# A two-layer gated cross-attention and mixture-of-experts kernel: layer 0's expert results stored block by block and gathered by token

## The chip, the core and the metric

The kernel runs on one core of a Trainium2 chip. The metric is the time on the device of one execution, in microseconds. Shown are the times of three executions and, apart from them, one profiled execution, from which every row below is taken. The engines are called PE (TensorE, its weight loads PEld), DVE (VectorE), ACT (ScalarE), POOL (GpSimd) and SP (SyncE). In this kernel SP only starts transfers; POOL computes and also starts the transfers that address rows by an index.

## The reference

There are 32 sequences of 128 tokens of width 128 (4,096 tokens, 32 token tiles), a context of 77 rows for each sequence, and two layers:

```python
x = x + tanh(g_xattn[0]) * cross_attention_0(layernorm(x), ctx)   # 8 heads
x = x + tanh(g_ffn[0])   * experts_0(layernorm(x))
x = x + tanh(g_xattn[1]) * cross_attention_1(layernorm(x), ctx)   # 16 heads
x = x + tanh(g_ffn[1])   * experts_1(layernorm(x))

# experts: of 8, the two best by a router; the result of a token is
y = w_1 * expert[e_1](token) + w_2 * expert[e_2](token)
# layer 0: (silu(token @ Wl1[:, :256] + b) * (token @ Wl1[:, 256:] + b)) @ Wl2 + bl2
# layer 1: gelu(token @ w1) @ w2
```

The router decides from the data which two experts a token goes to, so that the rows of one expert aren't known before the kernel runs.

## The kernel before

A function `order()` yields one list of steps, the plan. Each engine's program walks that list and issues its own share of every step; within an engine the order is fixed, and semaphores do the rest. The plan has four phases, which overlap by a few steps: attention of layer 0 (to about 260 us), experts of layer 0 (to about 410 us), attention of layer 1 (64 half-steps, to about 645 us), experts of layer 1 (to the end).

**Experts.** The 32 token tiles are dealt with in two halves of 16 tiles. A routed token's normalized row, `xm`, is 144 numbers wide: 128 values, and in the columns D and D+1 its place and its first expert. POOL writes each row twice, by an indirect DMA, into `x_rows`, where the rows of one expert stand together (kind `scatter`, L1686). Each half then has 39 blocks of 128 rows, every block with rows of one expert, so that layer 0 has 78 blocks. For a block:

- SP fetches its 128 rows ten steps ahead (`x_norm` or `x_far`, L694), a plain DMA of 72 KB.
- DVE works out where each row's result belongs, `result_at`, from the block's columns D and D+1 (L1492, kind `turn`), and copies the block's expert weights (L1504).
- PE turns the rows (L1009) and multiplies by the upper weights (L1019); ACT applies the gate (L1219); DVE multiplies gate and value into `hidden` (L1512, two instructions); PE multiplies by the lower weights (L1038); DVE adds the bias into `y_sb`, a ring of YR = 6 buffers (L1527).
- POOL scatters `y_sb` by `result_at` into `y_rows`, whose rows are ordered by token (kind `store`, L1693).

When all 39 blocks of a half have been scattered, the two results of a token tile are one plain transfer of 128 KB into `gathered`, a ring of GR = 3 (kind `load`): the 16 tiles of the first half are loaded by ACT's queue (L1232) between the blocks of the second half, the 16 of the second half by SP's queue (L734) in the half-steps u = 1, 3, ..., 31 of attention 1. DVE adds each pair into the residual `x_res` (kind `combine`, L1536, two instructions), for the second half at u = 4, 6, ..., 34.

**POOL's other work near it.** Between the scatters of layer 0's blocks 33 to 50 stand preparations for attention 1: `v1_ones` (a MEMSET of `v_flat`, L1629, and four copies, L1634) and eight `clear` steps (MEMSETs of `k_even` and `k_odd`, L1639). In attention 1 POOL multiplies each half-step's values into `v_flat` (L1648), which PE takes (L882); it adds the output bias to `x_res` (L1619), computes `rstd` (L1606, L1609) and `m_rstd` (L1655, L1657) of each group of four tiles, which DVE takes for `m_shift` (L1363), and scatters layer 1's rows (L1686).

**SP's other work near it.** Beside the fetches it moves attention 1's keys and queries through DRAM: `k_rows` (L701), `q_rows` (L704), `k_even` and `k_odd` (L721), `q_even` (L726).

Of the kernel before, what the change touches and what calls it, by code (L numbers as in the profile page):

```python
# [321 lines left out]
def flamingo_two_layers(nc, a, out):  # L323
# [49 lines left out]
    y_rows = [nc.dram_tensor(f"y_rows{k}", [(2 * HT + NO_TOKEN) * P, D], F32, kind="Internal").ap() for k in range(2 * HALVES)]  # L373
# [5 lines left out]
    with ExitStack() as stack:  # L379
# [239 lines left out]
        def _(sync):  # L619
# [29 lines left out]
            for t in plan:  # L649
# [30 lines left out]
                elif t[0] == "fetch":  # L680
# [13 lines left out]
                    sync.dma_start(x_in(i), x_rows[k][bass.ds(r, P), :]).then_inc(sem(f"x_in{i % XR}"), 16)  # L694
                elif t[0] == "rest" and t[1] in ("k1", "q1"):
# [9 lines left out]
                elif t[0] in ("k_load", "q_load"):  # L705
# [21 lines left out]
                elif t[0] == "load" and t[2] >= HT:  # L727
                    layer, b = t[1:]
                    c = layer * NSEQ + b
                    k = c // HT  # L730
                    for r in range(YR):
                        w.wait_ge(f"y_out{r}", landed(r, BLOCKS * (k + 1), YR))
                    w.wait_ge("combined", c - GR + 1)
                    sync.dma_start(gathered[:, c % GR, :, :], results(k, b % HT, 1).rearrange("p j n d -> p (j n) d")).then_inc(sem(f"gathered{c % GR}"), 16)  # L734
# [988 lines left out]
```

## Time and profile before

| what | value |
|---|---|
| three executions | 792.65, 792.13, 788.41 us (median 792.13) |
| profiled execution | 787.74 us, of which the span of its instructions 786.0 us |
| granted TensorE clock, mean | 0.952 |
| busy: PE, DVE, POOL, ACT | 681.0, 576.4, 476.2, 456.5 us |
| layer 0's experts | about 258 to 412 us |

Busy times are means over stages that differ: PE may be busy throughout one of them and wait for DVE in the next. So the rows below are read by stretches of the span. A timeline row gives an instruction's start and length, and in brackets how long its engine had been idle and what ended the idleness. Where rows stand with "x2" or "x4", neighbouring instructions of the same form are joined and the length is that of all.

### The profile page before, as it was taken

The numbers are of one execution on the slowest core, as the hardware profiler recorded it, in microseconds if no ns is written. First come the engines' busy times: TensorE is split into PE (matmuls) and PEld (weight loads), VectorE is DVE, ScalarE is ACT, GpSimd is POOL, SyncE is SP. The second block draws the span as 40 slices with busy tenths as digits, with TensorE's granted clock in tenths as the row PEclk, the third lists the DMA queues.
The fourth block names the chain that finished last, engine by engine and source line by source line (L and its number), as shares of the span: only waits on it lengthen the run. The fifth ranks groups of instructions, "written<-read, shape, count | busy, mean of one in ns | idle before, by whom it ended". The sixth has DMA issues, their size and how long they took to land.

```text
span 786.0 us, 17660 instructions
## 1 busy us (share of the span) xinstructions
PE 681.0 (87%) x5008; PEld 621.3 (79%) x5008; DVE 576.4 (73%) x2013; ACT 456.5 (58%) x1211; POOL 476.2 (61%) x693
## 2 busy tenths in 40 slices
PE   5889999999799789989888898989888885879986
PEld 4679988888688788988877787878777875868876
DVE  3578778778577587899796889888878763836762
ACT  2566766665455655766666776767666653434451
POOL 4124356666447777788564334767656677777771
PEclk9699999999899999999997999999989997999998
DMA  9526000000110234545633425524424113444645
GB/s 256 151 69 176 1 9 24 24 20 30 43 37 27 73 101 116 155 109 143 175 97 91 110 75 108 130 79 105 114 74 113 33 39 94 116 117 122 190 132 177
DMA packets 89934, 75.74 MB, mean 96 GB/s; under 512 B 28872, under 2 KB 78056, under 8 KB 89776
## 3 DMA queue, kind: packets, MB, share of 16 engines
q1 hardware_dynamic: 72144, 48.96, 24.6%
q0 software_dynamic: 9088, 19.68, 7.7%
q10 hardware_dynamic: 8608, 5.99, 2.7%
q8 instruction: 42, 0.69, 0.4%
q14 instruction: 52, 0.43, 0.2%
HBM read 44.99 MB, written 34.00 MB: 101 GB/s over the span
## 4 chain that ended last, share of the span: by engine, by line
PE 45%; DVE 23%; issue 10%; ACT 8%; POOL 7%; DMA 5%; DVEq 1%; ACTq 0%; POOLq 0%; SPq 0%
PE banks L1019 9%; PE banks L866 5%; PE banks L882 4%; PE banks L758 4%; DVE row_max L1259 4%; PE banks L1038 4%; DMA y_rows<-y_sb,result_at 3%; POOL x_rows L1686 3%; PE banks L760 3%; PE banks L759 3%; PE banks L822 3%; DVE prob L1262 3%; POOL y_rows L1693 2%; PE banks L846 2%; ACT vo L1143 1%
## 5 line engine op out<-in xcount | busy, mean ns | idle before, releaser
L1693 POOL DMA_INDIRECT y_rows<-y_sb,result_at x156 | 151.0, 968 | 56.5 <-issue 32.7
L1019 PE MATMUL banks<-xb,up 128*128 128x128 f32 x936 | 140.0, 287 | 17.2 <-DVE hidden L1512 5.7
L1686 POOL DMA_INDIRECT x_rows<-xm,row x128 | 127.5, 996 | 34.7 <-issue 29.7
L1019 PEld LDWEIGHTS banks<-xb,up 128*128 128x128 f32 x936 | 122.0, 199 | 24.5 <-issue 10.1
L1038 PE MATMUL banks<-down,hidden 128*128 x624 | 99.5, 284 | 9.8 <-DVE y_sb L1529 9.7
L1648 POOL TENSOR_TENSOR v_flat<-v_raw,row_head 104x64 f32<-104x64 f32 (+1 forms) x128 | 56.1, 466 | 73.5 <-ACT v_raw L1181 73.0
L1038 PEld LDWEIGHTS banks<-down,hidden 128*128 128x128 f32 x624 | 84.6, 197 | 13.1 <-issue 13.0
L882 PEld LDWEIGHTS banks<-v_flat,prob_t 128*128 128x128 f32 (+1 forms) x640 | 78.7, 195 | 12.4 <-ACT prob_t L1165 6.1
L882 PE MATMUL banks<-v_flat,prob_t 128*128 128x108 f32 (+2 forms) x640 | 84.9, 281 | 3.9 <-POOL v_flat L1648 2.0
L1259 DVE TENSOR_REDUCE row_max<-banks 128x8 f32<-128x616 f32 x96 | 75.6, 787 | 14.3 <-PE banks L837 7.2
L1614 POOL TENSOR_TENSOR prob<-prob,inv_sum 128x616 f32<-128x616 f32 x32 | 39.0, 1218 | 71.8 <-DVE inv_sum L1316 71.7
L1219 ACT ACTIVATE gate<-banks,block_bias 128x128 f32<-128x128 f32 x156 | 48.8, 364 | 44.5 <-PE banks L1019 43.0
L1504 DVE COPY up<-up 128x256 f32 x156 | 58.5, 375 | 11.0 <-issue 4.6
L866 PE MATMUL banks<-vo,prob_t 77*128 77x128 f32 x512 | 65.6, 284 | 0.0
L1165 ACT ACTIVATE prob_t<-banks 128x512 f32<-128x512 f32 (+1 forms) x128 | 48.6, 433 | 28.4 <-PE banks L856 28.4
L866 PEld LDWEIGHTS banks<-vo,prob_t 77*128 77x128 f32 x512 | 63.8, 200 | 0.0
L1223 ACT ACTIVATE hidden<-banks 128x256 f32<-128x256 f32 x78 | 29.9, 384 | 58.1 <-PE banks L1019 52.7
L1262 DVE TENSOR_TENSOR prob<-banks,row_max 128x616 f32<-128x616 f32 x75 | 59.9, 799 | 2.6
L1512 DVE SCALAR_TENSOR_TENSOR hidden<-banks,block_bias,gate 128x128 f32<-128x128 f32 x156 | 46.9, 341 | 9.8 <-ACT gate L1219 8.7
L1143 ACT ACTIVATE vo<-banks 77x512 f32<-77x512 f32 x64 | 37.9, 592 | 18.7 <-PE banks L760 17.7
L1529 DVE COPY y_sb<-banks 128x128 f32<-128x128 f32 x78 | 22.4, 288 | 35.4 <-DMA y_rows<-y_sb,result_at 23.7
L1275 DVE TENSOR_TENSOR k_t<-banks,k_t 128x308 fp32r<-128x308 f32 x64 | 29.9, 469 | 24.7 <-ACT k_t L1100 24.5
(216 smaller groups left out, 1666.0 us busy)
## 6 DMA issues: line engine op xcount, KB each, us to landing
x_norm<-x_rows SPq DMA_DIRECT2D x86, 72.0 KB
x_far<-x_rows SPq DMA_DIRECT2D x70, 72.0 KB
gathered<-y_rows ACTq DMA_DIRECT2D x32, 128.0 KB
q_rows<-up_raw SPq DMA_DIRECT2D x8, 512.0 KB, 2.8
q_even<-q_rows SPq DMA_DIRECT2D x12, 256.0 KB
q_odd<-q_rows SPq DMA_DIRECT2D x12, 256.0 KB
y_rows<-y_sb,result_at POOLq DMA_INDIRECT x156
k_rows<-up_raw SPq DMA_DIRECT2D x32, 77.0 KB
```

The costliest lines, as they stand in the source:

```text
L866: done = pe.matmul(banks[:, O_BANK, 0:D], prob_t[0:NKEY, b % 2, head, :], vo0[:, b % 2, head, :], start=head == 0, stop=head == NH0 - 1)
L882: done = pe.matmul(banks[:, O_BANK, half * width:half * width + cols], prob_t[0:rows, u % 2, c, :], v1_flat[0:rows, first:first + cols], s ...
L1019: done = pe.matmul(banks[:, UP_BANK[i % 2], part * P:(part + 1) * P], block_w[:, i % WR, part // 2, part % 2 * P:(part % 2 + 1) * P], xb[: ...
L1038: done = pe.matmul(banks[:, Y_BANK[i % 2], 0:D], hidden[:, i % HR, half, :], of_expert(flat[:, (2 * layer + half) * D:], i, D), start=half ...
L1165: act.activation(dst, banks[0:rows, PT_BANK[k], 0:len(chunks) * SEQ], ACT.Copy).then_inc(sem(f"prob_t{k}"))
L1219: act.activation(gate[:, i % 2, half, :], banks[:, UP_BANK[i % 2], half * P:(half + 1) * P], ACT.Silu, bias=block_bias[:, k, half, n:n + 1 ...
L1259: dve.tensor_reduce(m_view, s_view, AX.X, ALU.max).then_inc(sem("row_max"))
L1262: dve.tensor_tensor(prob_view.rearrange("p (k s) n -> p k s n", k=2), s_view, m_view.unsqueeze(3).to_broadcast([P, 2, 4, NKEY]), ALU.subtr ...
L1504: dve.tensor_copy(block_w[:, i % WR, 1 - layer, :], src[:, bass.ds(at, HID1)]).then_inc(sem("block_w_dve"))
L1648: pool.tensor_tensor(v1_rows[0:rows, b % 2, half, chunks[0]:chunks[-1] + 1, :, 0:DK1], v1_raw[0:rows, chunks[0]:chunks[-1] + 1, half, :, : ...
L1686: pool.indirect_dma_start(out=x_rows[i // HG][:, :], out_offset=bass.IndirectOffsetOnAxis(ap=row[:, n, c:c + 1], axis=0), in_=xm[:, i % 2, ...
L1693: pool.indirect_dma_start(out=y_rows[k][:, :], out_offset=bass.IndirectOffsetOnAxis(ap=result_at[:, i % (2 * YR):i % (2 * YR) + 1], axis=0 ...
```

## The change

Layer 0's results no longer go to their tokens by a scatter. Each of the 78 blocks is stored as it stands, one plain DMA of 128 rows into `y_rows[k]` at the block's place. The store is issued by SP, at the block's `store` step, which in SP's program stands right behind that step's fetch. It waits for the block's `y_sb`, and for the store three blocks earlier to have landed (KR = 3 semaphores `y_kept`); `y_sb` of a block still waits until its buffer's last store, six blocks earlier, has landed.

In exchange each token tile fetches its two results by token: two indirect DMAs on POOL, of 128 rows each, by the indices `y_place` into `gathered`. All 32 tiles load that way, so the 16 loads on ACT's queue and the 16 on SP's queue go. For the second half the loads stand at the half-steps of the list GATHERS, and each tile's sum three half-steps later.

`y_place` is worked out by DVE from `row`, the place to which the tile's row was scattered before: six instructions, the kind `places`, once for each half. The first half's stand in attention 0, the second half's behind `y_sb` of block 17. In layer 0, `result_at` and the two small copies that put place and expert into `xm` (L1400, L1401) go. Layer 1 keeps its scatters. The other edits join semaphores and shift their counts.

```diff
+GATHERS = list(range(1, 23, 2)) + [23, 27, 29, 33, 35]
+                    at.setdefault(u + step + 6, []).append(("places", layer, g // HG))
-        if u % 2 and u // 2 < HT:
-            step.append(("load", 0, HT + u // 2))
-        if u % 2 == 0 and 0 <= u // 2 - 2 < HT:
-            step.append(("combine", 0, HT + u // 2 - 2))
+        if u in GATHERS:
+            step.append(("load", 0, HT + GATHERS.index(u)))
+        if u - 3 in GATHERS:
+            step.append(("combine", 0, HT + GATHERS.index(u - 3)))
...
+                elif t[0] == "store" and t[1] < LAYER_BLOCKS:
+                    i = t[1]
+                    _, k, s = of_block(i)
+                    w.wait_ge("y_sb", i + 1)
+                    w.wait_ge(f"y_kept{i % KR}", landed(i % KR, i, KR))
+                    sync.dma_start(y_rows[k][s * P:(s + 1) * P, :], y_sb[:, i % YR, :]).then_inc(sem(f"y_kept{i % KR}"), 16)
...
-                    dve.tensor_copy(xm[:, s, :, D], token_at[:, tiles]).then_inc(sem("xm_place"))
-                    dve.tensor_copy(xm[:, s, :, D + 1], top_idf[:, s, :, 0]).then_inc(sem("xm_place"))
+                    if layer == 1:
+                        dve.tensor_copy(xm[:, s, :, D], token_at[:, tiles]).then_inc(sem("xm_place"))
+                        dve.tensor_copy(xm[:, s, :, D + 1], top_idf[:, s, :, 0]).then_inc(sem("xm_place"))
...
+                elif kind == "places":
+                    k = t[2]
+                    over = [P, 2, HT, NEXP]
+                    hit = passed[:, 0:2 * HT, :].rearrange("p (n j) e -> p n j e", n=2)
...
+                    dve.tensor_scalar(row_step[:, :], prefix[:, 0, NEXP - 1:2 * NEXP - 1], -float(REGION), None, ALU.add).then_inc(sem("place_step"))
+                    dve.tensor_copy(row_back[:, :, :], row[:, :, k * HT:(k + 1) * HT]).then_inc(sem("place_step"))
...
+                    dve.tensor_tensor(hit, row_back[:, :, :].unsqueeze(3).to_broadcast(over), region[:, :].unsqueeze(1).unsqueeze(1).to_broadcast(over),
+                                      ALU.is_ge).then_inc(sem("place_step"))
...
+                    dve.tensor_tensor(hit, hit, row_step[:, :].unsqueeze(1).unsqueeze(1).to_broadcast(over), ALU.mult).then_inc(sem("place_step"))
...
+                    dve.tensor_reduce(row_moved[:, :, :], hit, AX.X, ALU.add).then_inc(sem("place_step"))
...
+                    dve.scalar_tensor_tensor(y_place[:, :, k * HT:(k + 1) * HT], row_moved[:, :, :], float(REGION), row_back[:, :, :],
+                                             ALU.add, ALU.add).then_inc(sem("place_step"))
...
-                    w.wait_ge(f"y_out{i % YR}", landed(i % YR, i, YR))
+                    r = i - YR
+                    if r < LAYER_BLOCKS:
+                        w.wait_ge(f"y_kept{r % KR}", landed(r % KR, r + 1, KR))
...
+                elif kind == "load" and t[1] == 0:
+                    c = t[2]
+                    k = c // HT
+                    for r in range(KR):
+                        w.wait_ge(f"y_kept{r}", landed(r, BLOCKS * (k + 1), KR))
+                    w.wait_ge("combined", c - GR + 1)
+                    w.wait_ge("place_step", 6 * (k + 1))
+                    for n in (0, 1):
+                        pool.indirect_dma_start(out=gathered[:, c % GR, n, :], out_offset=None, in_=y_rows[k][:, :],
+                                                in_offset=bass.IndirectOffsetOnAxis(ap=y_place[:, n, c:c + 1], axis=0)).then_inc(sem(f"picked_up{c % GR}"), 16)
-                elif kind == "store":
+                elif kind == "store" and t[1] >= LAYER_BLOCKS:
```

PE's instructions keep their order. On three engines rows of the program move; the line numbers of the kernel after are its own.

POOL, layer 0's experts, from the last scatter of routed rows (`x_rows1`) into the second half. Before:

```order
L1686 DMA x_rows1<-xm,row 18304x144 x2
L1693 DMA y_rows0<-y_sb,result_at 6016x128 x17
L1629 MEMSET v1_flat 128x1440
L1634 COPY v1_flat<-row_head 128x40 x4
L1693 DMA y_rows0<-y_sb,result_at 6016x128
L1639 MEMSET k_even 96x1232
L1693 DMA y_rows0<-y_sb,result_at 6016x128
L1639 MEMSET k_even 96x1232
```

And after:

```order
L1727 DMA x_rows1<-xm,row 18304x144 x2
L1669 MEMSET v1_flat 128x1440
L1674 COPY v1_flat<-row_head 128x40 x4
L1679 MEMSET k_even 96x1232 x4
L1679 MEMSET k_odd 96x1232 x2
L1737 DMA gathered<-y_rows0,y_place 128x128 x2
L1679 MEMSET k_odd 96x1232
L1737 DMA gathered<-y_rows0,y_place 128x128 x2
L1679 MEMSET k_odd 96x1232
L1737 DMA gathered<-y_rows0,y_place 128x128 x10
```

The memsets, of which each had a scatter between itself and the next, stand in a row right behind the last scatter of routed rows; two of them are left among the first gathers.

POOL, attention 1, the half-step 13, with the normalization of a group (`m_rstd`). Before:

```order
L1648 TENSOR_TENSOR v1_flat<-v1_raw,row_head 128x32x8 x2
L1648 TENSOR_TENSOR v1_flat<-v1_raw,row_head 104x8x8 x2
L1655 TENSOR_SCALAR m_rstd<-m_mean_var 128x4
L1657 TENSOR_TENSOR m_rstd<-m_rstd,minus_half 128x4
L1619 TENSOR_TENSOR x_res<-x_res,bo1 128x128
```

And after:

```order
L1688 TENSOR_TENSOR v1_flat<-v1_raw,row_head 128x32x8 x2
L1688 TENSOR_TENSOR v1_flat<-v1_raw,row_head 104x8x8 x2
L1737 DMA gathered<-y_rows1,y_place 128x128 x2
L1695 TENSOR_SCALAR m_rstd<-m_mean_var 128x4
L1697 TENSOR_TENSOR m_rstd<-m_rstd,minus_half 128x4
L1659 TENSOR_TENSOR x_res<-x_res,bo1 128x128
```

A tile's two gathers stand behind `v_flat` and ahead of `m_rstd`; the same holds at the half-steps 21 and 29.

DVE, layer 0's experts, from `y_sb` of block 17 to the next copy of weights (`up1`; the TENSOR_LOAD reads the block's expert into a register, the ISA row belongs to the copy). Before:

```order
L1527 TENSOR_TENSOR y_sb<-banks,down_bias 128x128
L1492 SCALAR_TENSOR_TENSOR result_at<-x_norm,block_e 128x1
L602 TENSOR_LOAD expert_of
L1504 ISA
L1504 COPY up1<-up0 128x256
```

And after:

```order
L1564 TENSOR_TENSOR y_sb<-banks,down_bias 128x128
L1501 TENSOR_SCALAR row_step<-prefix 128x8
L1502 CAST row_back<-row 128x32
L1505 TENSOR_TENSOR passed<-row_back,region 128x256
L1508 TENSOR_TENSOR passed<-passed,row_step 128x256
L1510 TENSOR_REDUCE row_moved<-passed 128x32
L1512 SCALAR_TENSOR_TENSOR y_place<-row_moved,row_back 128x2x16
L619 TENSOR_LOAD expert_of
L1537 ISA
L1537 COPY up1<-up0 128x256
```

The six instructions of `places` stand between two blocks; `result_at` is gone here and in every other block of layer 0.

## Rows read from the trace of the kernel before

**Rows 1.** The page, section 1: busy time and share of the span, with instructions.

```profile
PE 681.0 (87%) x5008; PEld 621.3 (79%) x5008; DVE 576.4 (73%) x2013; ACT 456.5 (58%) x1211; POOL 476.2 (61%) x693
```

**Rows 2.** Stretches: length, busy us of PE, PEld, DVE, ACT, POOL, clock, DMA share, GB/s.

```profile
281.00:303.00 22.00, 17.65 (x138) 17.11 (x137) 18.53 (x89) 11.37 (x43) 16.59 (x20) 0.92 0.38 105
303.00:331.00 28.00, 28.00 (x250) 27.89 (x249) 23.35 (x93) 20.37 (x75) 21.39 (x25) 1.00 0.53 146
331.00:361.00 30.00, 26.57 (x223) 25.28 (x222) 29.26 (x90) 19.16 (x70) 26.36 (x29) 1.00 0.44 115
361.00:407.00 46.00, 41.71 (x337) 39.72 (x336) 39.78 (x162) 29.68 (x103) 28.65 (x30) 0.96 0.56 151
490.00:545.00 55.00, 49.11 (x378) 43.33 (x376) 47.68 (x157) 39.03 (x95) 38.26 (x65) 1.00 0.44 109
```

**Rows 3.** The chain of waits at 283 to 289 us: start, us, what.

```profile
285.37 0.08 DVE result_at L1492
```

**Rows 4.** Instructions on `y_sb`, 302 to 331 us: ns min/median/max, first and last start us.

```profile
L1527 DVE TENSOR_TENSOR y_sb<-banks,down_bias x19: 273/291/292, 303.8 to 331.2; 128x128 f32<-128x128 f32 x19
```

**Rows 5.** Timeline of DVE, 331 to 362 us: start, us, engine, line, operation.

```profile
331.18 0.29 DVE L1527 TENSOR_TENSOR y_sb<-banks,down_bias 128x128 f32<-128x128 f32 x1
...
331.69 1.51 DVE L1504 COPY up<-up 128x256 f32 x1
...
333.97 0.28 DVE L1504 COPY up<-up 128x256 f32 x1
...
361.38 0.27 DVE L1527 TENSOR_TENSOR y_sb<-banks,down_bias 128x128 f32<-128x128 f32 x1
```

**Rows 6.** Timeline of POOL in the same stretch.

```profile
331.74 1.32 POOL L1629 MEMSET v_flat<- 128x1440 f32 x1
333.12 0.72 POOL L1634 COPY v_flat<-row_head 128x40 f32<-128x40 f32 x4
...
341.92 1.14 POOL L1639 MEMSET k_even<- 96x1232 f32 x1
```

**Rows 7.** Timeline of DVE, a pair of blocks with one sum between them.

```profile
393.17 0.28 DVE L1527 TENSOR_TENSOR y_sb<-banks,down_bias 128x128 f32<-128x128 f32 x1
...
394.02 0.21 DVE L1492 SCALAR_TENSOR_TENSOR result_at<-x_norm,block_e 128x1 uint32<-128x1 f32 x1
...
396.26 0.27 DVE L1527 TENSOR_TENSOR y_sb<-banks,down_bias 128x128 f32<-128x128 f32 x1
```

**Rows 8.** Timeline of DVE: the operation nearest to the new unit's larger ones.

```profile
294.79 0.48 DVE L1466 TENSOR_REDUCE block_e<-passed 128x39 f32<-128x312 f32 x1
```

**Rows 9.** Timeline of DVE, attention of layer 0: one idle stretch and one copy.

```profile
242.81 0.19 DVE L1377 TENSOR_TENSOR scores<-banks,router_b 128x32 f32<-128x32 f32 x1 [0.84 <-PE banks L969]
...
248.57 0.38 DVE L1400 COPY xm<-token_at 128x4 f32<-128x4 f32 x1
```

**Rows 10.** Timeline of SP's issues: loads of keys, and fetches in a row.

```profile
346.90 1.42 SPq L721 DMA_DIRECT2D k_even<-k_rows  x2
...
364.09 1.97 SPq L694 DMA_DIRECT2D x_far<-x_rows  x3
```

**Rows 11.** The page, section 6: KB, and us from issue to landing.

```profile
q_rows<-up_raw SPq DMA_DIRECT2D x8, 512.0 KB, 2.8
```

**Rows 12.** Timeline of POOL around one group's normalization in layer 1.

```profile
486.21 1.04 POOL L1657 TENSOR_TENSOR m_rstd<-m_rstd,minus_half 128x4 f32<-128x4 f32 x1
...
489.87 1.11 POOL L1686 DMA_INDIRECT x_rows<-xm,row  x1 [0.21 <-issue]
491.29 0.96 POOL L1686 DMA_INDIRECT x_rows<-xm,row  x1 [0.30 <-issue]
```

**Rows 13.** Timeline of POOL at the last of these groups.

```profile
542.03 1.72 POOL L1648 TENSOR_TENSOR v_flat<-v_raw,row_head 128x256 f32<-128x256 f32 x4 [3.07 <-ACT v_raw L1181]
```

**Rows 14.** Timeline of DVE: who takes the result of group 11.

```profile
488.71 0.15 DVE L1363 SCALAR_TENSOR_TENSOR m_shift<-m_mean_var,m_rstd 128x4 f32<-128x4 f32 x1
```

**Rows 15.** The waits: engine, tile, line, releaser, then total us, times, longest us.

```profile
PE banks L882 <- POOL v_flat L1648: 2.0, 2, 1.7
```

More of the change, by code:

```diff
@@ L81 @@
 XR, YR, GR = 11, 6, 3
+KR = 3
 X_NEAR = 6
@@ L372, in flamingo_two_layers @@
     empty_rows = nc.dram_tensor("empty_rows", [NO_TOKEN * P, ROW], F32, kind="Internal").ap()
-    y_rows = [nc.dram_tensor(f"y_rows{k}", [(2 * HT + NO_TOKEN) * P, D], F32, kind="Internal").ap() for k in range(2 * HALVES)]
+    y_rows = [nc.dram_tensor(f"y_rows{k}", [(BLOCKS if k < HALVES else 2 * HT + NO_TOKEN) * P, D], F32, kind="Internal").ap()
+              for k in range(2 * HALVES)]
     k_rows = [nc.dram_tensor(f"k_rows{i}", [2, ROW1, HEAD_SETS, GK], F32, kind="Internal").ap() for i in (0, 1)]
@@ L596, in landed, with scattered_out @@
             return 16 * len(range(slot, max(n, 0), ring))
+        def scattered_out(slot, n):
+            return landed(slot, n, YR) - landed(slot, min(n, LAYER_BLOCKS), YR)
         def expert_register(eng, w, i):
@@ L726, in _ @@
                             sync.dma_start(q_stack[g % 2][n * ROW1:(n + 1) * ROW1, :, :], src).then_inc(sem("q_stack"), 16)
[L727 to L734, printed above, removed]
                 elif t[0] == "load_last":
@@ L1116, in _ @@
                         w.wait_ge("x_turned", LAYER_BLOCKS)
-                        w.wait_ge("result_at", LAYER_BLOCKS)
                     elif n:
@@ L1223, in _ @@
                         act.activation(hidden[:, i % HR, :, :].rearrange("p t n -> p (t n)"), banks[:, UP_BANK[i % 2], 0:HID1], ACT.Gelu).then_inc(sem("hidden"))
-                elif kind == "load" and t[2] < HT:
-                    layer, b = t[1:]
-                    c = layer * NSEQ + b
+                elif kind == "load" and t[1] == 1:
+                    b = t[2]
+                    c = NSEQ + b
                     k = c // HT
                     for r in range(YR):
-                        w.wait_ge(f"y_out{r}", landed(r, BLOCKS * (k + 1), YR))
+                        w.wait_ge(f"y_out{r}", scattered_out(r, BLOCKS * (k + 1)))
                     w.wait_ge("combined", c - GR + 1)
@@ L1353, in _ @@
                     w.wait_ge("m_shift", i)
-                    w.wait_ge("m_eps", i)
+                    w.wait_ge("m_rstd", 2 * i)
                     for j in range(GS):
@@ L1360, in _ @@
                     i = layer * NG + g
-                    w.wait_ge("m_rstd", i + 1)
+                    w.wait_ge("m_rstd", 2 * (i + 1))
                     w.wait_ge("xm", GS * (i - 1))
@@ L1628, in _ @@
                     w.wait_ge("pv", NSEQ)
-                    pool.memset(v1_flat[:, :], 0.0).then_inc(sem("v1_ones"))
-                    w.wait_ge("v1_ones", 1)
-                    w.wait_ge("row_head", 3)
+                    pool.memset(v1_flat[:, :], 0.0).then_inc(sem("clear"))
+                    w.wait_ge("clear", 1)
+                    w.wait_ge("constants", N_CONSTANTS + 3)
                     for ring in (0, 1):
                         for half in (0, 1):
-                            pool.tensor_copy(v1_rows[:, ring, half, :, :, DK1], row_head[:, :, :]).then_inc(sem("v1_ones"))
-                    w.wait_ge("v1_ones", 5)
+                            pool.tensor_copy(v1_rows[:, ring, half, :, :, DK1], row_head[:, :, :]).then_inc(sem("clear"))
+                    w.wait_ge("clear", 5)
                 elif kind == "clear":
@@ L1654, in _ @@
                     r = m_rstd[:, i % 2, :]
-                    pool.tensor_scalar(r, m_mean_var[:, :, 1], EPS, None, ALU.add).then_inc(sem("m_eps"))
-                    w.wait_ge("m_eps", i + 1)
+                    pool.tensor_scalar(r, m_mean_var[:, :, 1], EPS, None, ALU.add).then_inc(sem("m_rstd"))
+                    w.wait_ge("m_rstd", 2 * i + 1)
                     pool.tensor_tensor(r, r, minus_half[:, :], ALU.pow).then_inc(sem("m_rstd"))
```

89 lines of the change are left out of this document (52 added, 37 removed).

## The prediction

> **What bounds the kernel now.** I read the busy times first: PE leads with 87% of the span, DVE has 73%, POOL 61% [rows 1]. POOL, whose scatters the change removes, looks far from a bound, and means can't say what a stage is worth; so next the same by stretches [rows 2], then the chain of waits, then the timelines of DVE, POOL and SP where the change works.
>
> Layer 0's experts fall into four stretches [rows 2]. From 281 to 303 us PE is busy 17.65 of 22 us and the chain runs through DVE: DVE paces. From 303 to 331 PE is busy for all 28.00 us: PE paces, 18 block steps from the first to the last `y_sb`, 27.4 us, so 1.52 us a block [rows 4]. From 331 to 361 DVE is busy 29.26 of 30 us, but much of that is stalled: the copy of weights takes 1.51 us where a MEMSET of POOL runs beside it and 0.28 where none does [rows 5, 6]. There 17 blocks take 361.38 - 331.18 = 30.20 us, 1.78 a block, 17 x (1.78 - 1.52) = 4.4 us more than at PE's pace. From 361 to 407 blocks go in pairs of 396.26 - 393.17 = 3.09 us [rows 7], two at PE's pace (3.04) with hardly a remainder.
>
> In none of them do I find an engine that waits for POOL's scatters. The work taken off POOL pays only through DVE (no `result_at`, memsets elsewhere) and through POOL's queue at the end.
>
> **The change part by part.** All terms are against the profiled execution, 787.74 us: its span of 786.0 and 1.74 around it.
>
> *`result_at` and small copies.* A `result_at` takes 0.21 us alone [rows 7] and 0.08 of the chain [rows 3]; I take 0.15. From 281 to 303 DVE paces and about 11 blocks pass: 11 x 0.15 = 1.65, and with the two copies of a routed group there 1.9 (between 0.9 and 2.6). In 303 to 361 it is hidden by PE or by the stalls. In the pairs of 361 to 407 PE is busy 41.71 of 46 us, so 4.3 is the most that a faster DVE can give; 12 pairs with 0.15 each make 1.8 (0 to 4.3). In attention 0 the same two copies of the last group stand on DVE's way at 248.57 (0.38 [rows 9]): 0.4 (0 to 0.8). Sum 4.1.
>
> *Memsets.* Nine stalls cost 4.4 us, so about 0.5 each; they go from 331 to 361. Now v1_flat, its copies and six of the eight clears stand in a row: 1.32 + 0.72 + 6 x 1.14 = 8.9 us from about 303 us on [rows 6], some five blocks. If each block's copy is stalled once by 1.51 - 0.28 = 1.23, and DVE has 28 - 23.35 = 4.65 us idle in 28 [rows 2], 0.25 a block, the train costs 5 x 0.98 = 4.9 at most; at the 0.5 a stall that the trace shows, 2.5. I take 2.8. The two clears left among the gathers: 2 x 0.5 = 1.0. Together 4.4 - 2.8 - 1.0 = +0.6 gained (-1.5 to +4.4).
>
> That copy of 1.51 us next to a memset of 1.14, and at its own 0.28 without one, is a wait until the memset ends, not a slowdown of both. So says the Trainium skill too, "SBUF — State Buffer", section "Who interferes with whom": a copy in its two-port mode and GpSimd share one pair of ports, and whoever issues first has it for the whole instruction. By that rule a copy that comes at a random moment of a train waits half a memset, 0.57, less the idle 0.25, so five of them cost 1.6 and the sum would be 1.2 better; the row shows a copy that came just as the memset began, which agrees.
>
> *`places`.* Six DVE instructions. Two products and a reduction over 256 numbers: nearest row 0.48 for 312 [rows 8]; three small ones near 0.21 [rows 7]: 3 x 0.48 + 3 x 0.21 = 2.1, with overlap 2.0. The first unit stands ahead of `scores`, where DVE had 0.84 idle [rows 9]: 1.2 lost. The second is behind block 17, around 308 us, where PE paces with DVE 17% idle but the train is near: 1.2 (0 to 2.0).
>
> *Stores on SP.* 78 plain DMAs of 64 KB that the trace doesn't show. An issue costs between nothing and a fetch's 1.97 / 3 = 0.66 [rows 10]; a fetch has first to read its row from a table, so I take 0.4. Two new waits. SP waits for `y_sb`, and behind it stand the next fetch (ten blocks ahead, slack enough) and the loads of keys and queries. DVE's `y_sb` waits for the store six blocks back to have landed, and behind it stand all of DVE's work and so PE's. It has 6 x 1.52 = 9.1 us; a transfer of 512 KB lands in 2.8 [rows 11]. Where keys are loaded, a pair of blocks asks of SP 1.42 + 2 x 0.66 + 2 x 0.4 = 3.5 us against 3.09 available: over six such pairs SP falls 2.7 us behind, within 9.1 - 2.8 = 6.3. So mostly hidden; I put 1.0 (0 to 4.6).
>
> *Gathers on POOL.* 64 indirect DMAs replace 78. The trace has none that reads by index; nearest is the scatter of a routed row's pair, 492.25 - 489.87 = 2.4 us a pair [rows 12]; a free lower end is nothing. In the first half nobody is close behind: POOL has all of 361 to 407, and a load was hidden before. The first gather waits for all 39 stores, and behind it stand two clears for `k_odd`, needed only in attention 1. In the second half a pair stands ahead of `m_rstd` at u = 13, 21, 29. `m_rstd` of group 11 ends at 486.21 + 1.04 = 487.25 and DVE takes it at 488.71 [rows 12, 14], 1.46 later, and POOL idled 0.5 before: 2.4 - 2.0 = 0.4 lost; read in the same way, 0.4 at u = 29 and 1.2 at u = 13 (of three alike, one stands). At u = 37 two pairs, of u = 33 and 35, stand ahead, 4.8 us, against 3.07 idle [rows 13] and some 0.7 of slack: 1.0. That is 3.0; DVE has some idle to give it back, so 2.5 (0 to 3.0). The ACT and SP loads that go were hidden. At 412 us one scatter less ahead of the first `v_flat`, for which PE waits 2.0 us in all [rows 15]: 0.3 (0 to 1.7).
>
> *Sum.* Gained 4.1 + 0.6 + 0.3 = 5.0; lost 1.2 + 1.2 + 1.0 + 2.5 = 5.9. Net 0.9 lost: 788.6 for an execution like the profiled one. That one was the fastest of four; the three others have their median at 792.13. The middle of all four (787.74, 788.41, 792.13, 792.65) is 790.3, and 790.3 + 0.9 = 791.2 is what I predict.
>
> **The rivals.**
>
> *R1, faster: the stalls go and aren't paid back.* Then memsets give all 4.4, the second `places` hides for all but 0.3, stores cost nothing, gathers 1.0: 4.1 + 4.4 + 0.3 - 1.2 - 0.3 - 1.0 = 6.3 gained, 784.0. For it: in 303 to 331 PE paces and DVE idles. Against it: idle of 0.25 a block is a fifth of one stall.
>
> *R2, slower: POOL runs late in attention 1.* From 490 to 545 POOL is busy 38.26 of 55 us [rows 2]; five pairs of gathers add 12 and make it 91%. If `v_flat` comes late, PE waits for it at once. It decides where the idle of 3.07 ahead of `v_flat` [rows 13] falls to zero: with a pair of 2.4 it doesn't, with one that takes 3.1 or that follows two row scatters it does. At 1.3 for each of the five pairs, 6.5 more: 797.7. Against it: few of these pairs meet the scatters.
>
> *R3, slower: SP's one queue.* With 0.66 a store a pair of blocks needs 1.42 + 4 x 0.66 = 4.06, and six such fall 5.8 us behind; if the landing in a filled queue doubles to 5.6, the ring's slack is 3.5, and DVE's `y_sb` waits 2.3, and again where queries and odd keys are loaded: 4.6 in place of 1.0, 794.8. For it: a pair of key loads alone takes 1.42 us of SP [rows 10]. Against it: it needs both the dear store and the slow landing.
> The Trainium skill, "DMA: Bandwidth & Descriptors", section "Queues, rings and completion order", has each engine take turns between the queues' rows, and each row in its own order. By that a store behind key loads waits for them, where the scatters had a row of their own; that is R3's mechanism, and no row here shows a plain store in that queue.
>
> **How the numbers follow.** Forecast (net within a few us) 0.44, R1 0.30, R2 0.15, R3 0.11. What a measurement of this kernel can't tell from no change is 0.5%, 4 us. The forecast's own range is 787 to 795: the sum of its unknowns, mainly memsets and pairs. Of its 0.44, 0.36 is within 0.5%, 0.04 on each side. R1 gives 0.24 faster and 0.06 same; R2 0.13 slower and 0.02 same; R3 (just over the bound) 0.07 slower and 0.04 same. In all 0.28 faster, 0.48 same, 0.24 slower. For 8 in 10 the range takes in R1's price and R2's: 784 to 798.
>
> **What would show it.** `result_at`: the stretch of the first blocks shorter by about 2 us. Memsets: copies of 1.1 to 1.5 us gone after 331 us, four to six of them between 303 and 312, and the pace after that 1.5 us a block; if none appears in the train, R1. `places`: six rows of 2.0 us, and `scores` 1.2 later. Stores: no wait of DVE's `y_sb` for a store; any over 2 us in all is R3. Gathers: rows of about 1 us on POOL, `m_shift` waiting for `m_rstd` near u = 13 and 37; PE waiting for `v_flat` by more than 5 us in all is R2. The forecast is wrong in kind if attention 1 loses or gains more than 4 us, or if DVE's copies stall by anything but memsets.

## The result and the profile after

The kernel after takes 802.59 us in the median of 10 executions, the kernel before 790.43 (10 executions, on the same chip): ratio 1.0155, with an interval of 1.0121 to 1.0189. It is some 12 us slower; forecast were 791.2 and a range that ended at 798. The profiled execution's span is 797.8 us, 11.8 more than before. The page's busy times, to be held against [rows 1]:

```profile
PE 688.8 (86%) x5008; PEld 628.4 (79%) x5008; DVE 567.3 (71%) x1931; ACT 455.9 (57%) x1211; POOL 464.1 (58%) x679
```

DVE and POOL have less to do, 9 and 12 us, and the span is longer all the same. So the loss is waiting. The waits of the kernel after (engine, tile, line, releaser; total us, times, longest us):

```profile
DVE y_sb L1564 <- DMA y_rows<-y_sb: 10.6, 7, 2.6
DVE m_shift L1375 <- POOL m_rstd L1697: 9.4, 5, 5.7
PE banks L895 <- POOL v_flat L1688: 4.6, 3, 2.1
```

The first line is new: DVE waits seven times for a stored block before it may write the next `y_sb`. The third was 2.0 us before [rows 15], and the second was this:

```profile
DVE m_shift L1363 <- POOL m_rstd L1657: 6.6, 2, 6.2
```

Where in the program the difference arises is seen from the start of the same instruction in both traces:

| instruction of DVE | before, us | after, us | difference |
|---|---|---|---|
| `y_sb` of block 14 | 301.09 | 300.29 | -0.8 |
| `y_sb` of block 18 | 309.52 | 309.51 | 0.0 |
| `y_sb` of block 33 | 331.18 | 331.04 | -0.1 |
| `y_sb` of block 42 | 347.79 | 344.51 | -3.3 |
| `y_sb` of block 57 | 374.00 | 380.69 | +6.7 |
| `y_sb` of block 77, the last | 411.13 | 416.91 | +5.8 |
| attention 1, first tile into `x_res` | 432.13 | 435.83 | +3.7 |
| its 17th tile | 545.42 | 551.32 | +5.9 |
| its 18th tile | 553.03 | 561.89 | +8.9 |
| its 30th tile | 638.89 | 647.74 | +8.9 |
| its 32nd tile, the last | 648.11 | 659.30 | +11.2 |

From block 14 on, three places lose most: blocks 42 to 57 (10.0 us), attention 1 up to its 30th tile (5.2, of which 3.0 in one step), and its last two tiles (2.3). Two gain most: blocks 33 to 42 (3.1) and the start of attention 1 (2.1). The table starts behind the first `places`, whose loss is told with its term below.

**Blocks 42 to 57.** SP's issues, before (350.56 to 354.17) and after (347.47 to 352.23), for one pair of blocks with a pair of key loads; L711 are the fetches, L717 the stores:

```profile
350.56 1.42 SPq L721 DMA_DIRECT2D k_even<-k_rows  x2
352.97 1.15 SPq L694 DMA_DIRECT2D x_norm<-x_rows  x2
354.17 1.41 SPq L721 DMA_DIRECT2D k_even<-k_rows  x2
```

```profile
347.47 1.58 SPq L744 DMA_DIRECT2D k_even<-k_rows  x2
350.05 0.35 SPq L711 DMA_DIRECT2D x_far<-x_rows  x1
350.50 0.38 SPq L717 DMA_DIRECT2D y_rows<-y_sb  x1
351.36 0.34 SPq L711 DMA_DIRECT2D x_far<-x_rows  x1
351.81 0.38 SPq L717 DMA_DIRECT2D y_rows<-y_sb  x1
352.23 1.43 SPq L744 DMA_DIRECT2D k_even<-k_rows  x2
```

Before, one such round took 354.17 - 350.56 = 3.61 us; now 352.23 - 347.47 = 4.76, and the next four take 4.6 to 4.9. The issues are short, but between a key load's end (349.06) and the fetch at 350.05 lies 1.0 us in which SP reads the fetch's row into a register. The chain of waits names it (start, us, what):

```profile
349.11 0.77 SPq L664
...
350.50 2.05 DMA y_rows<-y_sb
...
352.75 0.29 DVE y_sb L1564
```

SP reads the register (L664), then issues the fetch, then the store, which is 2.05 us later on its way to the `y_sb` that waited for it. PE could do a pair in about 3.

**Attention 1, half-step 37.** POOL in the kernel after (L1737 gathers, L1727 row scatters, L1688 `v_flat`, L1697 `m_rstd`):

```profile
545.85 1.00 POOL L1737 DMA_INDIRECT gathered<-y_rows,y_place  x1 [0.16 <-issue]
547.15 0.96 POOL L1737 DMA_INDIRECT gathered<-y_rows,y_place  x1 [0.30 <-issue]
...
548.76 1.01 POOL L1727 DMA_INDIRECT x_rows<-xm,row  x1 [0.17 <-issue]
550.07 0.97 POOL L1727 DMA_INDIRECT x_rows<-xm,row  x1 [0.30 <-issue]
551.07 1.92 POOL L1688 TENSOR_TENSOR v_flat<-v_raw,row_head 128x256 f32<-128x256 f32 x4
...
553.29 1.04 POOL L1697 TENSOR_TENSOR m_rstd<-m_rstd,minus_half 128x4 f32<-128x4 f32 x1
```

Between 545.85 and 554 POOL is never idle for more than 0.3 us; before, 3.07 us of idleness stood ahead of the same `v_flat` [rows 13]. The rows of PE and DVE that wait for it:

```profile
553.24 1.34 PE L895 MATMUL banks<-v_flat,prob_t 128*128 128x108 f32 x10 [1.73 <-POOL v_flat L1688]
```

```profile
554.37 0.43 DVE L1375 SCALAR_TENSOR_TENSOR m_shift<-m_mean_var,m_rstd 128x4 f32<-128x4 f32 x1 [1.36 <-POOL m_rstd L1697]
```

**The last two tiles.** TensorE's granted clock there (length, busy us of PE, PEld, DVE, ACT, POOL, clock, DMA share, GB/s), before and after:

```profile
639.00:648.00 9.00, 6.37 (x51) 5.75 (x51) 5.33 (x36) 2.31 (x10) 5.91 (x9) 1.00 0.19 58
648.00:659.30 11.30, 8.66 (x50) 8.23 (x50) 5.64 (x37) 2.31 (x10) 6.38 (x10) 0.69 0.19 56
```

The work is the same, and PE takes 8.66 us for what took 6.37: the mean clock is 0.69, between the two levels of 1.2 and 2.4 GHz, ahead of which PE had waited 2.12 us for `v_flat` (1.66 before, without a fall). Of the eleven runs below three more profiles show the fall (e3 0.58, e6 0.57, e11 0.58, over about the same stretch) and the eight others don't (1.00), though in e2, e5 and e7 PE waits 2.13 us for `v_flat` at the same place. So these 2.3 us are not put down to the change.

**Blocks 14 to 42.** The row of memsets and the second `places`, on POOL and on DVE:

```profile
304.42 4.51 POOL L1679 MEMSET k_even<- 96x1232 f32 x4
```

```profile
302.48 1.25 DVE L1537 COPY up<-up 128x256 f32 x1 [0.15 <-issue]
304.79 0.91 DVE L1537 COPY up<-up 128x256 f32 x1 [0.20 <-issue]
...
306.32 0.46 DVE L1501 TENSOR_SCALAR row_step<-prefix 128x8 f32<-128x8 f32 x1
...
308.21 0.19 DVE L1512 SCALAR_TENSOR_TENSOR y_place<-row_moved,row_back 128x32 uint32<-128x32 f32 x1
308.68 0.40 DVE L1537 COPY up<-up 128x256 f32 x1 [0.28 <-issue]
```

Two copies of weights are stalled, 1.25 and 0.91 us, not five. `places` runs from 306.32 to 308.40, 2.1 us, and the pace from block 17 to 18 is 3.4 us. From 33 to 42 the old stalls are gone.

### The profile page after: what moved, and what is told of

Its sections match the earlier page's. It is cut to its first block, busy times and chain, and to the rows that moved or that the text cites. A ratio compares the mean times of both kernels' runs of the same rounds, so it can differ in the third digit from the quotient of the medians.

```text
span 797.8 us, 17598 instructions
## 1 busy us (share of the span) xinstructions
PE 688.8 (86%) x5008; PEld 628.4 (79%) x5008; DVE 567.3 (71%) x1931; ACT 455.9 (57%) x1211; POOL 464.1 (58%) x679
## 4 chain that ended last, share of the span: by engine, by line
PE 42%; DVE 20%; issue 10%; POOL 10%; ACT 9%; DMA 5%; SPq 2%; DVEq 1%; ACTq 0%; POOLq 0%
PE banks L1032 7%; PE banks L879 5%; PE banks L1051 4%; PE banks L895 4%; POOL x_rows L1727 3%; PE banks L773 3%; DMA y_rows<-y_sb,result_at 3%; DVE row_max L1271 3%; PE banks L775 3%; PE banks L835 3%; PE banks L774 3%; DVE prob L1274 2%; POOL y_rows L1744 2%; PE banks L859 2%; POOL v_flat L1688 2%
## 5 line engine op out<-in xcount | busy, mean ns | idle before, releaser
L1032 PE MATMUL banks<-xb,up 128*128 128x128 f32 x936 | 144.3, 294 | 17.0 <-DVE hidden L1545 9.4
L1727 POOL DMA_INDIRECT x_rows<-xm,row x128 | 127.5, 996 | 38.3 <-issue 31.1
L1032 PEld LDWEIGHTS banks<-xb,up 128*128 128x128 f32 x936 | 126.5, 205 | 24.0 <-DVE up L1537 8.1
L1051 PE MATMUL banks<-down,hidden 128*128 x624 | 101.3, 287 | 10.0 <-DVE y_sb L1566 6.8
L1737 POOL DMA_INDIRECT gathered<-y_rows,y_place x64 | 62.4, 975 | 64.2 <-DMA y_rows<-y_sb 38.2
L1051 PEld LDWEIGHTS banks<-down,hidden 128*128 128x128 f32 x624 | 86.4, 201 | 14.3 <-issue 14.1
L1744 POOL DMA_INDIRECT y_rows<-y_sb,result_at x78 | 75.3, 966 | 25.7 <-issue 17.7
L1688 POOL TENSOR_TENSOR v_flat<-v_raw,row_head 104x64 f32<-104x64 f32 (+1 forms) x128 | 56.4, 467 | 41.6 <-ACT v_raw L1193 41.1
L1537 DVE COPY up<-up 128x256 f32 x156 | 51.6, 331 | 19.3 <-issue 12.5
```

What stands on the lines that cost most here:

```text
L1032: done = pe.matmul(banks[:, UP_BANK[i % 2], part * P:(part + 1) * P], block_w[:, i % WR, part // 2, part % 2 * P:(part % 2 + 1) * P], xb[: ...
L1051: done = pe.matmul(banks[:, Y_BANK[i % 2], 0:D], hidden[:, i % HR, half, :], of_expert(flat[:, (2 * layer + half) * D:], i, D), start=half ...
L1537: dve.tensor_copy(block_w[:, i % WR, 1 - layer, :], src[:, bass.ds(at, HID1)]).then_inc(sem("block_w_dve"))
L1688: pool.tensor_tensor(v1_rows[0:rows, b % 2, half, chunks[0]:chunks[-1] + 1, :, 0:DK1], v1_raw[0:rows, chunks[0]:chunks[-1] + 1, half, :, : ...
L1727: pool.indirect_dma_start(out=x_rows[i // HG][:, :], out_offset=bass.IndirectOffsetOnAxis(ap=row[:, n, c:c + 1], axis=0), in_=xm[:, i % 2, ...
L1737: pool.indirect_dma_start(out=gathered[:, c % GR, n, :], out_offset=None, in_=y_rows[k][:, :], in_offset=bass.IndirectOffsetOnAxis(ap=y_pl ...
```

## The experiments

Theory A: SP's queue is full while keys are loaded. Its rival B: stores are issued in time, but land late behind the key loads. Theory C: in attention 1 the gathers hold up POOL's other work; its rival D: attention 1's loss has another cause. Ratios are to the kernel before, run in turn on the same chip; 1% is 7.9 us.

| run | ratio | interval |
|---|---|---|
| the kernel after | 1.0155 | 1.0121 to 1.0189 |
| e1_fixed_rows | 1.0020 | 0.9986 to 1.0055 |
| e2_store_act | 1.0418 | 1.0376 to 1.0461 |
| e3_late_gathers | 1.0100 | 1.0063 to 1.0137 |
| e4_plain_second | 1.0064 | 1.0033 to 1.0095 |
| e5_store_act_lag | 0.9994 | 0.9958 to 1.0029 |
| e6_act_lag_late | 0.9954 | 0.9923 to 0.9985 |
| e7_lag_late_places | 0.9950 | 0.9915 to 0.9985 |
| e8_lag_late_odd | 0.9987 | 0.9949 to 1.0025 |
| e9_lag_late_dense | 0.9928 | 0.9897 to 0.9959 |
| e10_before_row | 1.0024 | 0.9992 to 1.0057 |
| e11_keep_result_at | 0.9986 | 0.9954 to 1.0017 |

### e1_fixed_rows: SP without its register reads

```diff
+                    if layer == 0:
+                        sync.dma_start(x_in(i), x_rows[k][0:P, :]).then_inc(sem(f"x_in{i % XR}"), 16)
+                        continue
                     r = row_register(row_of[0:1, k, s:s + 1], SLOTS - P)
```

> Kernel after, with layer 0's 78 fetches from one constant place instead of the row that a register gives: SP reads no register there (the blocks hold the rows of the first place only, so the sums are of other rows). Order, bytes and queue of every transfer stay. Theory A (SP's issue is full): a pair of blocks with a pair of key loads takes SP about 4.75 us after the change, of which two register reads are some 1.3 to 1.7; without them it needs about 3.2, DVE's waits for stored blocks (10.6 us, 7 times) fall below 2, and the time falls by 7 to 9 us, to about 794. Theory B (the store is issued in time but lands late behind the key loads in the same queue): the waits stay near 10 us and the time near 802.

1.0020 against 1.0155: 10.6 us less, where 7 to 9 were expected. DVE's waits for stored blocks are gone altogether. SP's rows for the same round:

```profile
346.89 1.36 SPq L747 DMA_DIRECT2D k_even<-k_rows  x2
348.30 0.46 SPq L711 DMA_DIRECT2D x_norm<-x_rows  x1
348.86 0.37 SPq L720 DMA_DIRECT2D y_rows<-y_sb  x1
349.27 0.43 SPq L711 DMA_DIRECT2D x_norm<-x_rows  x1
349.80 0.38 SPq L720 DMA_DIRECT2D y_rows<-y_sb  x1
350.22 0.65 SPq L747 DMA_DIRECT2D k_even<-k_rows  x1
```

From key load to key load 350.22 - 346.89 = 3.33 us instead of 4.76, with the same transfers in the same order in the same queue. The stores that stand behind the key loads now land in time. B falls, A holds; the two register reads, with the gaps around them, make 1.4 us of the round.

### e2_store_act: the stores on ACT

```diff
-                    sync.dma_start(y_rows[k][s * P:(s + 1) * P, :], y_sb[:, i % YR, :]).then_inc(sem(f"y_kept{i % KR}"), 16)
+                    act.dma_start(y_rows[k][s * P:(s + 1) * P, :], y_sb[:, i % YR, :]).then_inc(sem(f"y_kept{i % KR}"), 16)
```

> Kernel after, with the 78 plain stores issued by ACT at the same step instead of SP. Theories A and B both take DVE's waits for stored blocks away: about 8 to 10 us less, 793 to 795. Rival: ACT, which then waits for y_sb of an earlier block in its own order, passes the wait on to the gate of the next block, and the time stays above 799.

Far slower, 1.0418: the rival, and more than it said. The chain of waits shows a loop of three engines:

```profile
331.02 0.30 DVE y_sb L1564
...
331.35 0.35 ACTq L1236
...
331.80 0.64 ACT gate L1225 x2
...
332.46 0.39 DVE hidden L1545 x2
...
333.00 0.30 DVE y_sb L1564
```

`y_sb` releases the store on ACT, behind which ACT's next gate stands; the gate releases `hidden`, and that `y_sb`. The loop takes 333.00 - 331.02 = 1.98 us, and every block takes that, where PE alone needs 1.44 (e5 below). The issue itself is only 0.35 us of the loop; it is its place in ACT's order, between `y_sb` and the gate, that closes it.

### e5_store_act_lag: the same, one block step later

```diff
-            step += [("down", first + s - 4), ("store", first + s - 4)]
+            step.append(("down", first + s - 4))
+            if layer == 1:
+                step.append(("store", first + s - 4))
+        if layer == 0 and 0 <= s - 5 < LAYER_BLOCKS:
+            step.append(("store", s - 5))
```

> Kernel after, with the 78 plain stores issued by ACT, each one block step later than SP did, so that ACT finds y_sb ready. Theory A (SP's full issue cost 9.7 us, and the loop of 1.95 us in the run with stores on ACT was the wait for y_sb of the same step): DVE's waits for stored blocks go, the pace of blocks 19 to 33 is 1.45 to 1.5, and the time is 9 to 10 us below the kernel after, about 1.002 of before. Rival (an issue on ACT, 0.35 us and its wait, is itself too dear there): the pace stays above 1.6 us a block and the ratio above 1.01.

0.9994, 12.7 us below the kernel after, some 3 more than expected. No wait for a stored block is left, and the pace is PE's (instructions on `y_sb`: ns min/median/max, first and last start us):

```profile
L1570 DVE TENSOR_TENSOR y_sb<-banks,down_bias x13: 273/291/293, 312.2 to 329.5; 128x128 f32<-128x128 f32 x13
```

12 steps in 329.5 - 312.2 = 17.3 us are 1.44 us a block. So a store on ACT costs no time there, if ACT does not stand waiting for it.

### e3_late_gathers and e4_plain_second: attention 1

```diff
-        if u in GATHERS:
-            step.append(("load", 0, HT + GATHERS.index(u)))
...
         step += tasks.get(u, [])
+        if u in GATHERS:
+            step.append(("load", 0, HT + GATHERS.index(u)))
```

> Kernel after, with the second half's gathers behind the half-step's routing tasks (behind m_rstd, token_w and the scatters of routed rows) instead of ahead. Theory C (gathers on POOL delay m_rstd, and the values v_flat, in attention 1): the waits of DVE's m_shift for m_rstd fall from 9.4 us to the 6.6 of before and the jump of 3 us at half-step 37 shrinks to 1 or less; 2 to 3 us less, about 800. Theory D (what attention 1 loses has nothing to do with POOL): 802 to 803, and the jump stays.

1.0100, 4.3 us less than the kernel after, though the two intervals still overlap by a little. The waits:

```profile
DVE m_shift L1375 <- POOL m_rstd L1697: 7.6, 3, 5.7
PE banks L895 <- POOL v_flat L1688: 5.1, 4, 2.1
```

`m_shift` waits 7.6 instead of 9.4, so that at half-steps 13, 21 and 29 the delay is gone; but PE's waits for `v_flat` are not less, and the jump at half-step 37 is still there: 550.70 to 560.90 us for the 17th and 18th tile, 10.2 us, against 7.6 before. That part of the expectation missed: there it is not the order within a half-step, but two pairs of gathers in a stretch that POOL has no room for.

```diff
+                elif t[0] == "load" and t[1] == 0 and t[2] >= HT:
...
+                    sync.dma_start(gathered[:, c % GR, :, :], y_rows[k][row:row + 2 * P, :].rearrange("(n p) d -> p n d", p=P)).then_inc(sem(f"gathered{c % GR}"), 16)
...
-                elif kind == "load" and t[1] == 0:
+                elif kind == "load" and t[1] == 0 and t[2] < HT:
```

> Kernel after, with the second half's 16 tiles loaded as one plain transfer each on SP's queue at the same half-steps (two blocks as they stand, not the token's rows). POOL has no gathers in attention 1 then. Theory C: attention 1's loss against before, 5 us, falls to 1 or less: 797 to 799. Theory D: 802 to 803.

1.0064, 7.2 us less, where 4 to 6 were expected. From its first tile of attention 1 (437.72 us) to its 30th (645.97) this run takes 1.5 us more than before; the kernel after took 5.2 more. Of each of the two waits one is left, as long as the longest of its kind before (6.2 us, and 1.7 [rows 15]):

```profile
PE banks L903 <- POOL v_flat L1696: 1.7, 1, 1.7
DVE m_shift L1383 <- POOL m_rstd L1705: 6.2, 1, 6.2
```

So C holds and D falls: gathers on POOL cost 3.7 us in attention 1 by the traces, and by the times 7 us, give or take 4. (The fall of the clock behind the 30th tile, 2.3 us, stands in the one profile and not in the other; whether the times hold such falls isn't shown.)

### e6 to e9: both edits joined, and where the gathers should stand

e6 joins e5 and e3.

> As e5_store_act_lag, and the second half's gathers behind the half-step's routing tasks as in e3_late_gathers. If the two losses are separate (SP's issue in layer 0, gathers ahead of m_rstd in attention 1) they add up: 4 us less than e5_store_act_lag, ratio 0.997 to 0.999. If attention 1's loss came from the late end of layer 0, no further gain: 1.002.

0.9954, for the first time clear of the kernel before. It is 3.2 us below e5, near the 4 of the sum, but the two intervals overlap, and the traces don't show the gain where it should arise. From the first to the 30th tile of attention 1 they take:

| gathers of the second half | us |
|---|---|
| none on POOL (before, e10, e4) | 206.8, 207.8, 208.3 |
| ahead of the routing tasks (the kernel after, e1, e2, e5) | 211.9, 212.3, 212.2, 211.5 |
| behind them (e3, e6, e7, e11) | 207.9, 211.1, 210.6, 211.0 |

That gathers on POOL cost some 4 us there is borne out by seven traces. That the late place gives it back stands in e3 alone: in e6, e7 and e11 `m_shift` waits less too (6.9 to 7.6 us in all, 10.5 in e5), and yet the stretch is hardly shorter.

e7 adds this, which takes the second `places` to the end of layer 0's experts:

```diff
+        if layer == 0 and s == LAYER_BLOCKS + 1:
+            step.append(("places", 0, 1))
```

> As e6_act_lag_late, with the second half's `places` at the end of layer 0's experts, behind y_sb of block 75, instead of behind block 17. There 17 to 18 lost 1.6 us (3.2 us for a block); at the end the blocks run out and DVE waits. Theory: 1 to 2 us less than e6_act_lag_late. Rival (PE, which paces from block 18 on, had that time anyway): no change within 0.5 us.

0.9950, the same, where 1 to 2 us less had been expected. Its trace shows no long step after block 17 any more, but 2 us more between the blocks 74 and 77: moved, not saved.

e8 and e9 differ from e6 only in the list of half-steps (first e8's, then e9's):

```diff
-GATHERS = list(range(1, 23, 2)) + [23, 27, 29, 33, 35]
+GATHERS = list(range(1, 32, 2))
...
-GATHERS = list(range(1, 23, 2)) + [23, 27, 29, 33, 35]
+GATHERS = [u for n in range(8) for u in (3 * n + 1, 3 * n + 2)]
```

> As e6_act_lag_late, with the second half's gathers at every odd half-step from 1 to 31, instead of up to 23 and then 27, 29, 33 and 35. Theory C: the backlog at half-step 37 goes (no pair is near it), but pairs at 25 and 31 stand beside scatters of routed rows; sum between 1 us less and 1 us more than e6_act_lag_late. If attention 1 still jumps by 2 to 3 us at half-step 37, the backlog isn't the gathers'.

0.9987, 2.6 us above e6, where 1 had been expected at most; the intervals overlap. At half-step 37 the jump is gone, as theory C says; 3.1 us are lost from the 14th to the 15th tile instead.

> As e6_act_lag_late, with the second half's 16 gathers at half-steps 1, 2, 4, 5, 7, 8 and so on to 23, ahead of the scatters of routed rows, instead of up to 35. Theory C (the jump of 3 us at half-step 37 is POOL's backlog: two pairs of gathers between pairs of scatters, no idle left): the jump goes, PE's waits for v_flat return to the 2.0 us of before, and the time is 2 to 3 us less than e6_act_lag_late, ratio 0.991 to 0.993. Rival: POOL now waits for the sums of tiles in its order, v_flat is late in the first 24 half-steps instead, and nothing is gained.

0.9928, the best of all, but its interval and that of e6 overlap: the 2 us aren't shown. PE's waits for `v_flat` were expected to fall to the 2.0 us of before; they are 4.6. The jump at half-step 37 is gone (7.09 us ahead of before at both tiles), and another of 2.9 us stands from the 10th to the 11th tile, where POOL now has gathers next to scatters:

```profile
486.15 1.73 POOL L1694 TENSOR_TENSOR v_flat<-v_raw,row_head 128x256 f32<-128x256 f32 x4
488.04 0.98 POOL L1743 DMA_INDIRECT gathered<-y_rows,y_place  x1 [0.16 <-issue]
489.32 0.95 POOL L1743 DMA_INDIRECT gathered<-y_rows,y_place  x1 [0.30 <-issue]
...
490.93 1.00 POOL L1733 DMA_INDIRECT x_rows<-xm,row  x1 [0.17 <-issue]
492.23 0.98 POOL L1733 DMA_INDIRECT x_rows<-xm,row  x1 [0.30 <-issue]
493.23 1.22 POOL L1694 TENSOR_TENSOR v_flat<-v_raw,row_head 128x256 f32<-128x256 f32 x2
```

Each of the three lists (e6, e8, e9) puts POOL's overload elsewhere, and loses some 3 us at one place, where pairs of gathers and pairs of scatters stand with hardly anything but `v_flat` between them.

### e10_before_row and e11_keep_result_at: the two gains alone

e10 is the kernel before with `v1_ones` and the eight clears in one block step:

```diff
-    out = [[("v1_ones",)]] + [[("clear", 0, heads)] for heads in range(HEAD_SETS)] + [[("k1", 0)], []]
+    out = [[("v1_ones",)] + [("clear", n, heads) for n in (0, 1) for heads in range(HEAD_SETS)]] + [[]] * HEAD_SETS + [[("k1", 0)], []]
```

> Kernel before, with v1_ones and all eight clears in one block step, in a row, and nothing else changed (scatters by token stay). It prices the memset term alone: predicted gain 4.4 less 2.8 for the row, 1.6 us; the kernel after showed its row stall two copies, not five (1.25 and 0.91 us), which would make 3 us: ratio 0.996 to 0.998. Rival: the row holds POOL for 11 us, the scatters behind it come late, y_sb's six buffers run out and DVE waits: 0 or a loss.

1.0024, no gain: the rival. The scatters stand behind the row in POOL's order, `y_sb`'s six buffers fill, and DVE waits 5.74 us:

```profile
333.49 4.61 POOL L1640 MEMSET k_even<- 96x1232 f32 x4
338.05 4.60 POOL L1640 MEMSET k_odd<- 96x1232 f32 x4
342.81 0.98 POOL L1694 DMA_INDIRECT y_rows<-y_sb,result_at  x1 [0.17 <-issue]
```

```profile
345.71 0.29 DVE L1528 TENSOR_TENSOR y_sb<-banks,down_bias 128x128 f32<-128x128 f32 x1 [5.74 <-DMA y_rows<-y_sb,result_at]
```

So while the scatters stay on POOL, a row at this place gains nothing; in the kernel after it stands where nobody waits for POOL.

e11 is e6 with `result_at` and the two copies back in layer 0 (the three conditions `if layer == 1` removed, and their semaphores' counts set back).

> As e6_act_lag_late, with layer 0's result_at of every block and the small copies into xm back (their results are not used). It prices their removal: predicted 4.1 us, so 4 us more than e6_act_lag_late, ratio 0.999 to 1.001. If PE and the fetches set the pace also in the first and last stretch, less than 1 us.

0.9986 against 0.9954: 2.5 us, with intervals that overlap. Its trace agrees: from block 2 to block 77 it gains 4.5 us on the kernel before, e6 6.7, so 2.2 for `result_at`.

## Why the prediction was wrong, step by step

**Stores on SP: the step that failed.** The mechanism stood there as rival R3, with 0.11; its place (DVE's `y_sb` behind SP, blocks with key loads) was right, its size was not. Predicted 1.0 us, at most 4.6; measured 10.0 in the trace and 10.6 by e1. I had added up issue lengths to 3.5 us a round, when SP is in order and the time between its issues counts as well; the round took 4.76. The trace of before held most of the answer: 3.61 us from key load to key load without any store, for which my terms give 1.42 + 2 x 0.66 = 2.74, while PE needs 2.9 for a pair (1.44 a block in e5). SP was full already, and what it fell behind was taken up by the fetches' lead of ten blocks: the list of waits of before has none for a fetched block. Stores have a lead of six, and no row said so because nobody waited. Two stores put 4.76 - 3.61 = 1.15 us into the round, with what lies between, where I had 0.8. I had also drawn R3's mechanism from the wrong place, the landing in a shared queue. e1 refutes it, and in the kernel after the store that `y_sb` waited for was 2.05 us on its way, not the 5.6 of R3. What SP's reads of a fetch's row take (ns min/median/max):

```profile
L664 SPq TENSOR_LOAD <-row_of x156: 261/268/815, 227.8 to 759.4; - x156
```

The one of 0.77 us behind a key load is among the longest. Of a register read, the Trainium skill states a floor of about 600 ns ("DMA: Bandwidth & Descriptors", section "Latency and other measured facts"). The trace doesn't agree: half of the reads take 268 ns or less, and from a store's end to the next fetch, with a read between, there are 0.48 us (350.88 to 351.36).

**Gathers on POOL.** Predicted 2.5 us, none above 3.0; measured 3.7 by the traces of the kernel after and e4. The mechanism and two of the places (`m_shift` for `m_rstd`, half-step 37) were as written: at half-steps 13, 21, 29 and 37 `m_shift` waits 0.65, 0.48, 1.17 and 1.36 us, where 1.2, 0.4, 0.4 and 1.0 were put. At half-step 37 the tiles lost 3.0 instead of 1.0, because `v_flat` came late too: R2's mechanism, in one place. The price of a pair was right, 1.00 + 0.30 + 0.96 us against 2.4. R2's own condition (PE waiting over 5 us for `v_flat`) was not met, with 4.6.

**Memsets.** Predicted +0.6; the row stalled two copies by 0.97 and 0.63 us more than their own length, not five by half a microsecond each. Together that is 1.6 us, where 2.8 was put. The blocks from 33 to 42 gained 3.1, and those from 33 to 50 3.7 in e5 (26.52 us instead of 30.20), where no wait for a stored block covers it; the two clears left among the gathers made copies of 1.28 and 1.79 us there, 2.5 above their own length in all, instead of 1.0. PE's pace was also taken too slow: 1.52 us a block has one step of 2.66 in it, and from block 17 to 33 the mean is 1.46. e10 shows what the sum had left open: a row gains nothing at its place while the scatters stay.

The copy of 1.51 us in [rows 5] stands beside the memset of `v_flat`, 1.32 us, not beside one of 1.14. It ends 0.14 us behind that memset's end, and the eight other held copies of before end 0.15 to 0.16 behind theirs: a wait until the memset ends, as written. But five of the nine are recorded as starting 0.05 to 0.29 us ahead of the memset that holds them, so these rows don't show that the first to issue goes first.

**`result_at` and copies.** Predicted 4.1; e11 gives 2.5 and the traces 2.2. By single traces, e11 against e6, the blocks up to 17 gave 0.4 us where 1.9 was put, the pairs from 50 on 0.6 instead of 1.8, and the blocks from 42 to 50, where the prediction had it hidden, 1.2. So the sum was too large, and more than half of the gain found lies where none was put.

**`places`.** Predicted 1.2 and 1.2. The first made `scores` 1.65 us later: it starts 6.53 us behind the start of the last `row_max` ahead of it (236.32 to 242.85), and 4.88 before (237.93 to 242.81); the ten other traces with `places` there have 6.52 or 6.53, e10 without it 4.87. At block 0 1.1 of that is left. The table doesn't show it, as this execution was 1.6 us ahead when it came there. The second cost 1.7 from block 17 to 18, and about as much at the end in e7.

**Start of attention 1.** Predicted 0.3, found 2.1. DVE's wait for `up_raw` there is 1.80 us where it was 4.06, and no scatter stands ahead of `v_flat`; the granted clock over the stretch also differs (0.82 and 0.76). From the last `y_sb` to the first tile the eleven traces of kernels with the change take 18.3 to 20.2 us, those of before and e10 21.0 and 21.4; which part of the change makes it was not tried.

So gains of 5.0 were forecast, and the two places of the table that gain have 5.2, which is luck, as the terms differ (0.6 and 0.3 were put there); losses of 5.9 were forecast, and 10.0 and 5.2 came at two places alone. R1, the rival with the largest chance, was nearer about the stalls and wrong about the stores. With the stores off SP's queue (e5) the loss is gone within the interval; of the runs that also move the gathers e6, e7 and e9 are clear of before, by some 4 to 6 us, and e8 and e11 are not.

## What to carry to other kernels

An engine that only starts transfers can be the bound, and its busy time doesn't show it: price its queue from start to start of the same issue in successive rounds, with the register reads in between, and compare that with the pace of the loop. A queue that is full without harm, since its transfers have a long lead, has no room for a transfer on whose landing a short ring waits. And a wait placed on an engine in whose order the next round's work stands closes a loop; one step later it cost nothing here.

## What the runs showed of the hardware

- A read of a register by SP behind a key load takes the queue about 0.8 to 1.0 us (0.77 in the chain of waits, 1.0 from the key load's end to the fetch), and between a store and the next fetch about 0.5 us; with a fixed address the fetch follows after 0.05. The read itself took 0.27 us in the middle of 156, and 0.82 at most.
- A gather of 128 rows by index into SBUF holds POOL as long as a scatter: 0.94 to 1.18 us, 0.96 in the middle, with 0.30 between two; a scatter of routed rows takes 0.95 to 1.23, 0.97 in the middle.
- Of five copies of DVE in the row of memsets two were held, 1.25 and 0.91 us; the others took 0.40 to 0.57.
